# Loading keys' weights first, values in five units, logits in column groups, new instruction orders in a gated cross-attention and expert kernel

### Which function is being tuned?

```python
def _L0_xattn_ref(query, key, value, ..., key_padding_mask, attn_mask, Wq, bq, Wk, bk, Wv, bv, Wo, bo):
    ...
    q = (query @ Wq.T + bq).reshape(B, T, H, D).transpose(0, 2, 1, 3)
    k = (key @ Wk.T + bk).reshape(B, S, H, D).transpose(0, 2, 1, 3)
    v = (value @ Wv.T + bv).reshape(B, S, H, D).transpose(0, 2, 1, 3)
    scores = jnp.einsum('bhtd,bhsd->bhts', q, k) * scale + attn_mask[None, None, :, :]
    scores = jnp.where(pad, -jnp.inf, scores)
    probs = jax.nn.softmax(scores, axis=-1)
    out = jnp.einsum('bhts,bhsd->bhtd', probs, v)
    return out.transpose(0, 2, 1, 3).reshape(B, T, E) @ Wo.T + bo

def _L0_ffn_ref(x, shared_up, shared_down, routed_up, routed_down, router_w):
    ...
    shared = einsum(gelu(xt @ shared_up), shared_down)
    probs = jax.nn.softmax(xt @ router_w.T, axis=-1)
    topk_p, topk_i = jax.lax.top_k(probs, TOP_K)          # TOP_K = 4
    gate = zeros_like(probs) with topk_p at topk_i
    act = gelu(einsum('th,reh->tre', xt, routed_up)) * gate[:, :, None]
    return shared + jnp.einsum('tre,rhe->th', act, routed_down)

x = x + tanh(g_xattn) * _L0_xattn_ref(_layernorm(x), ctx, ctx, ..., fside_SxS2, Wq, ...)
x = x + tanh(g_ffn) * _L0_ffn_ref(_layernorm(x), shared_up, ..., router_w)
```

### What was edited?

The load of the joint weights of keys and values is split. The keys' half and the first 412 columns of the context are issued ahead of x, the values' half behind x. Values are made from 128-row chunks of the flattened 1232 context rows, two chunks to a unit, in five units, in place of one 77-row chunk per batch, two to a unit, in eight units; the scratch in DRAM becomes one row of 272 floats per context row. The router's logits are computed transposed: the router weights, padded from 16 to 32 columns, are the stationary operand, and the four token tiles go to four column groups, each with 128 moving columns; ScalarE copies the result to SBUF (R), TensorE transposes it back (RT), and VectorE goes on from there. All numbers of `DUE` are new, so the orders of all engines and the dealing of banks change.

```diff
-V_UNITS = B // BPG
+V_ROWS = 2 * P
+V_UNITS = -(-CTX // V_ROWS)
...
+RW = P // TILES
...
     "PE": {
-        "K": (708, 848, 1249, 1735, 4696, 9503,),
-        "V": (988, 1949, 2253, 2426, 2643, 2890, 3234, 3473,),
+        "K": (807, 947, 2287, 2427, 2567, 2707,),
+        "V": (1175, 1694, 1867, 2114, 2921,),
...
-        "R": (7408, 11290, 14980, 18885, 22819, 30774, 36285, 46706,),
+        "R": (7251, 11070, 15004, 18260, 22065, 30220, 36131, 41894,),
+        "RT": (7603, 11220, 15154, 18516, 22299, 30952, 36267, 42513,),
...
     "SP": {
-        "XIN": (0, 1672, 4318, 9961, 14094, 17976, 24471, 26730,),
+        "XIN": (0, 2389, 3703, 10170, 14002, 17683, 23449, 25326,),
...
-        "VOUT": (1630, 2638, 3520, 3562, 4234, 4276, 4696, 5662,),
+        "VOUT": (1750, 2434, 2911, 5791, 6790,),
...
-        v_scr = dram("v_scr", [V_UNITS, S, 2 * E])
+        v_scr = dram("v_scr", [CTX, E + D])
...
-        w_rt = sb("w_rt", [P, C * N_ROUTED])
+        w_rt = sb("w_rt", [P, C * RW])
...
+        lg_t = bv_b[:, 0:P]
...
+        def value_chunks(i):
+
+            return [(r0, min(P, CTX - r0), j) for j, r0 in enumerate(range(V_ROWS * i, min(V_ROWS * (i + 1), CTX), P))]
...
             def store_values(i):
                 wait_free(sp, ("V", (i,)))
-                sp.dma_start(v_scr[i], v_st[0:S, i % VB, :]).then_inc(v_stored[i % VB], 16)
+                for r0, n, j in value_chunks(i):
+                    sp.dma_start(v_scr[r0:r0 + n, 0:E], v_st[0:n, i % VB, j * E:(j + 1) * E]).then_inc(v_stored[i % VB], 16)
...
-                sp.wait_ge(v_stored[i % VB], 16 * (i // VB + 1))
-                v_b = v_scr[i][:, j * E:(j + 1) * E].rearrange("s (c d) -> s c d", c=C)
+                for i in range(b * S // V_ROWS, (b * S + S - 1) // V_ROWS + 1):
+                    sp.wait_ge(v_stored[i % VB], 32 * (i // VB + 1))
+                v_b = v_scr[b * S:(b + 1) * S, 0:E].rearrange("s (c d) -> s c d", c=C)
...
             sp.dma_start(b_qk[:, :], bqk).then_inc(bias_in, 16)
+            sp.dma_start(w_kv[:, 0, :], wkvT[:, 0:C * E]).then_inc(wk_in, 16)
+            sp.dma_start(ctx_t[:, :, 0:KW[0]], ctxT[:, :, 0:KW[0]]).then_inc(ctx_in, 16)
             load_x(0)
-            sp.dma_start(w_kv.rearrange("p a n -> p (a n)"), wkvT).then_inc(kv_in, 16)
-            sp.dma_start(ctx_t[:, :, 0:KW[0]], ctxT[:, :, 0:KW[0]]).then_inc(ctx_in, 16)
+            sp.dma_start(w_kv[:, 1, :], wkvT[:, C * E:]).then_inc(wv_in, 16)
...
+            def take_logits(n):
+                u = ("R", (n,))
...
+                wait_full(act, u)
+                nc.scalar.activation(lg_t[:, :], bank(u)[:, 0:P], ACT.Copy).then_inc(bank_free[BANK[u]], 1)
...
             def shift_logits(n):
-                u = ("R", (n,))
-                lg = bank(u)[:, 0:TILES * N_ROUTED].rearrange("p (t n) -> p t n", t=TILES)
+                u = ("RT", (n,))
+                lg = bank(u)[:, 0:P].rearrange("p (t n) -> p t n", t=TILES)[:, :, 0:N_ROUTED]
...
             def values(i):
...
-                for j in range(2):
-                    b = 2 * i + j
-                    mm = whole(bank(u)[0:S, j * E:(j + 1) * E],
-                               [(ctx_t[:, c, b * S:(b + 1) * S], w_half(w_kv, 1, c, 0, E)) for c in range(C)])
+                for r0, n, j in value_chunks(i):
+                    mm = whole(bank(u)[0:n, j * E:(j + 1) * E],
+                               [(ctx_t[:, c, r0:r0 + n], w_half(w_kv, 1, c, 0, E)) for c in range(C)])
...
-                for t in range(TILES):
-                    mm = whole(bank(u)[:, t * N_ROUTED:(t + 1) * N_ROUTED],
-                               [(x2_t[:, c, t * P:(t + 1) * P], w_rt[:, c * N_ROUTED:(c + 1) * N_ROUTED])
-                                for c in range(C)])
+                for c in range(C):
+                    for t in range(TILES):
+                        mm = nc.tensor.matmul(bank(u)[RW * t:RW * t + RW, 0:P], w_rt[:, RW * c:RW * c + RW],
+                                              x2_t[:, c, t * P:(t + 1) * P], start=c == 0, stop=c == C - 1)
                 mm.then_inc(bank_full[BANK[u]], 1)
+
+            def transpose_logits(n):
+                u = ("RT", (n,))
+                refill(u)
+                wait_free(pe, ("R", (n,)))
+                nc.tensor.transpose(bank(u)[:, 0:P], lg_t[:, :], ident[:, :]).then_inc(bank_full[BANK[u]], 1)
```

More of the change, by code:

```diff
@@ L90 @@
 TABLE_STEPS = 18
+RW = P // TILES
 DUE = {
     "PE": {
[42 rows of a table removed]
-        "TURN": (23453, 23563, 24620, 24664, 24895, 25265, 25401, 26054, 26098, 26516, 26560, 26784, 27605, 28005,
[9 rows of a table removed]
-        "DOWN": (24090, 24708, 25031, 25170, 25537, 25867, 26142, 26421, 27174, 27649, 27818, 28464, 28677, 29283,
[4 rows of a table removed]
[43 rows of a table added]
+        "TURN": (23337, 23554, 23690, 24091, 24322, 24458, 24923, 25195, 25239, 25752, 25796, 26197, 26710, 26754,
[9 rows of a table added]
+        "DOWN": (23826, 24135, 24502, 24689, 24828, 25283, 25378, 25657, 25840, 26333, 26520, 26615, 27873, 27968,
[4 rows of a table added]
@@ L154 @@
     },
     "ACT": {
[L156 to L161, removed]
[15 rows of a table removed]
-        "REXP": (7688, 11600, 15248, 19225, 23199, 31086, 36551, 47001,),
@@ L178 @@
-        "U": (7946, 8134, 12036, 12224, 15582, 15770, 19559, 19838, 23331, 23604, 31319, 31507, 37254, 38309, 47414,
-            47581,),
-        "DU": (49843, 51440, 51708, 52055, 52402, 52923, 53096, 53443, 53964, 54137, 54658, 54831, 55178, 55525,
-            55959, 56219,),
-        "TURN": (23664, 23777, 24692, 24749, 24967, 25337, 25473, 26126, 26183, 26588, 26645, 26856, 27677, 28176,
[9 rows of a table removed]
-        "DOWN": (24383, 25154, 25660, 26265, 27467, 28457, 29438, 30084, 31234, 32128, 32680, 34436, 35392, 36082,
-            36869, 37409, 38603, 38977, 40465, 41435, 41978, 42620, 42990, 43364, 44319, 44961, 45596, 45970, 46690,
-            47720, 48311, 48681, 49225, 50257, 50713, 51267,),
+        "K": (975, 1115, 2730, 2790, 3394, 3928,),
@@ new lines @@
+        "XT": (1175, 1233, 3336, 3454, 4886, 4944, 11527, 11585, 15138, 15196, 19340, 19398, 24856, 25093, 28833,
+            28948,),
+        "Q": (1549, 1722, 4607, 4672, 6772, 6837, 11893, 12066, 15734, 15892, 19711, 19884, 26999, 27172, 30820,
+            31873,),
+        "EXP": (2394, 2850, 3512, 3720, 4044, 4399, 5002, 5210, 5621, 5829, 6093, 6564, 7216, 7456, 7742, 7950, 9010,
[16 rows of a table added]
+        "REXP": (7722, 11507, 15466, 18680, 22609, 31144, 36652, 42679,),
+        "U": (8452, 8640, 12305, 12551, 15486, 15674, 18700, 18888, 22890, 23078, 30592, 30885, 37229, 38014, 43052,
+            43112,),
@@ new lines @@
+        "DU": (46951, 47907, 48442, 51124, 51297, 51644, 52165, 52338, 52685, 53206, 53379, 53726, 54160, 54420,
+            54941, 55114,),
+        "TURN": (23409, 23626, 23762, 24204, 24394, 24530, 25036, 25267, 25324, 25824, 25881, 26269, 26782, 26839,
[9 rows of a table added]
+        "DOWN": (24119, 24625, 24951, 25501, 26133, 26643, 28572, 28657, 30507, 31059, 32070, 32853, 33817, 35305,
+            35390, 35883, 37088, 38816, 40162, 40754, 41511, 42079, 42453, 43496, 44264, 44726, 45096, 45470, 46455,
+            47046, 47595, 48182, 49210, 49628, 49998, 50416,),
@@ L195 @@
     },
     "DVE": {
[3 rows of a table removed]
-        "MASK": (1267, 4578, 7364, 12148, 16114, 18842, 22722, 30207,),
-        "ROWS": (1033, 2245, 9357, 13676, 17479, 24274, 26572, 32658,),
[9 rows of a table removed]
-        "MAX": (2100, 2526, 2684, 3065, 3305, 3381, 4678, 4990, 5555, 5833, 6195, 6318, 6764, 6998, 7241, 7464, 9281,
[14 rows of a table removed]
-        "GATE": (7716, 11740, 15316, 19293, 23243, 31242, 36707, 47159,),
-        "IDX": (8898, 12368, 15769, 19853, 23680, 31732, 37871,),
-        "W": (8647, 8820, 12704, 12796, 16418, 16897, 20778, 21055, 24118, 24666, 31992, 32109, 39150, 39872, 47988,
-            49486,),
@@ L230 @@
-        "DW": (50361, 50523, 51795, 51883, 52174, 52262, 52489, 52577, 52665, 53063, 53306, 53394, 53637, 53725,
-            53813, 53901, 54454, 54542, 54630, 54718, 54961, 55204, 55447, 55535, 55778, 56021, 56109, 56197, 56306,
-            56394, 56482, 56570,),
-        "TABLE": (20198, 38216,),
-        "STAGE": (22822, 23100, 23945, 24488, 24923, 25059, 25575, 25639, 26082, 26450, 26514, 26812, 27559, 28276,
[4 rows of a table removed]
-        "DOWN": (24831, 25293, 25990, 26702, 27832, 28587, 30307, 30394, 31572, 32340, 33099, 34866, 35882, 36177,
-            37347, 37784, 38882, 39668, 41314, 41713, 42297, 42715, 43402, 44054, 44594, 45224, 45705, 46373, 47009,
-            47815, 48406, 49003, 50026, 50618, 51135, 51535,),
@@ L242 @@
-        "SUM": (44149, 44375, 44681, 45011, 46160, 46518, 46788, 47547, 48726, 49090, 49296, 50206, 50754, 50980,
-            51296, 52019, 52753, 52908, 53151, 53482, 53989, 54144, 54299, 54806, 55049, 55292, 55623, 55866,),
+        "V": (1376, 1925, 2068, 3047, 3942,),
```

(119 more changed lines are left out.)

### What did one profiled run look like?

One profiled execution on the slowest core, in us unless ns is written; L12 is line 12 of the kernel. 1 busy time (PEld: TensorE's weight loads), 2 busy tenths in 40 slices (PEclk: granted clock), 3 DMA queues, 4 the chain that ended last, 5 costly groups with the idle time before them and its releaser, 6 DMA issues.

```text
span 584.8 us, 12112 instructions
## 1 busy us (share of the span) xinstructions
PE 540.2 (92%) x3636; PEld 443.5 (76%) x3636; DVE 403.5 (69%) x1290; ACT 370.2 (63%) x971; POOL 279.2 (48%) x287
## 2 busy tenths in 40 slices
PE   4899799999999995997999999999899899999997
PEld 2467778777886874887889788888799798886665
DVE  2485785998796996674488554667644569676997
ACT  1374797668875683964488999877586346442111
POOL 2000100755717337037675577767777766765000
PEclk9999899999999998899999999999999999999999
DMA  6226933547525519488765654677965998983773
GB/s 223 84 31 162 330 80 81 156 119 234 143 68 192 150 47 153 108 275 256 223 191 151 195 161 151 190 231 155 246 173 159 315 324 270 301 305 106 303 240 115
DMA packets 97975, 108.16 MB, mean 185 GB/s; under 512 B 42724, under 2 KB 85228, under 8 KB 97240
## 3 DMA queue, kind: packets, MB, share of 16 engines
q1 hardware_dynamic: 85624, 77.88, 46.7%
q0 software_dynamic: 12288, 29.51, 14.7%
HBM read 56.29 MB, written 48.55 MB: 179 GB/s over the span
## 4 chain that ended last, share of the span: by engine, by line
PE 60%; SPq 10%; ACT 9%; DMA 8%; DVE 5%; issue 4%; POOL 3%; another core or an unknown queue 2%; DVEq 0%; POOLq 0%; ACTq 0%
PE bank L1275 37%; PE bank L1497 7%; SPq L592 5%; PE bank L1449 4%; ACT soft L774 4%; PE bank L1351 4%; PE bank L1471 3%; DMA x_in<-in_x 3%; POOL ys L1248 3%; SPq L581 2%; PE bank L1339 2%; DMA ys<-x_res 2%; DMA soft<-ys 1%; DVE st L896 1%
## 5 line engine op out<-in xcount | busy, mean ns | idle before, releaser
L1248 POOL DMA_INDIRECT ys<-y_sb,early x144 | 145.1, 1007 | 65.7 <-issue 38.7
L1238 POOL DMA_INDIRECT xs<-xrow,slot x112 | 111.3, 993 | 98.3 <-DVE slot L1065 66.4
L774 ACT ACTIVATE soft<-soft,nmx 128x77 f32<-128x77 f32 x512 | 132.7, 353 | 17.6 <-DVE nmx L945 17.4
L1275 PE MATMUL bank<-v_blk,soft 128*128 128x136 f32 x640 | 82.4, 286 | 4.5 <-DMA v_blk<-v_scr 3.2
L1275 PEld LDWEIGHTS bank<-v_blk,soft 128*128 128x128 f32 x640 | 79.0, 195 | 8.3 <-issue 4.4
L1275 PE MATMUL bank<-x_t,w_up 128*128 128x128 f32 x576 | 75.0, 277 | 2.6 <-DVE w_up L1155 2.6
L1275 PEld LDWEIGHTS bank<-x_t,w_up 128*128 128x128 f32 x576 | 71.8, 192 | 5.6 <-issue 3.9
L1497 PE MATMUL bank<-w_ffn,hid 128*128 x288 | 74.1, 387 | 1.0 <-issue 0.6
L1230 POOL TENSOR_TENSOR rstd<-ve,neg_half 128x2 f32<-128x2 f32 (+1 forms) x24 | 20.2, 844 | 93.4 <-DVE ve L903 93.2
L936 DVE SCALAR_TENSOR_TENSOR soft<-bank,am_b 128x308 f32<-128x308 f32 x128 | 54.6, 469 | 8.7 <-PE bank L1339 4.3
L1155 DVE COPY w_up<-w_ffn 128x256 f32 x144 | 39.3, 316 | 30.7 <-PE bank L1275 21.6
(11 more groups left out here) (113 smaller groups left out, 807.4 us busy)
## 6 DMA issues: line engine op xcount, KB each, us to landing
early<-xs SPq DMA_DIRECT2D x144, 129.0 KB, 2.6
soft<-ys SPq DMA_DIRECT2D x28, 640.0 KB, 6.5
xrow<-xrow SPq DMA_DIRECT2D x28, 384.0 KB, 4.0
xs<-in_pad SPq DMA_DIRECT2D x34, 129.0 KB
x_in<-in_x SPq DMA_DIRECT2D x8, 512.0 KB, 4.3
w_ffn<-in_wffn SPq DMA_DIRECT2D x1, 4096.0 KB, 13.7
ys<-x_res SPq DMA_DIRECT2D x7, 512.0 KB, 4.5
out_rows<-xn SPq DMA_DIRECT2D x28, 128.0 KB
```

The lines of the kernel that those rows point to most:

```text
L774: last = nc.scalar.activation(s, s, ACT.Exp, bias=nmx[:, r, HPC * c + h:HPC * c + h + 1])
L1238: nc.gpsimd.indirect_dma_start(xs[s][:, :], bass.IndirectOffsetOnAxis(ap=slot[:, n % 2, t, k:k + 1], axis=0), xrow[:, n % 2, t, k, :], Non ...
L1248: nc.gpsimd.indirect_dma_start(ys[s][:, :], bass.IndirectOffsetOnAxis(ap=xg[:, q % XG, b, E:E + 1].bitcast(U32), axis=0), y_sb[:, q % YR, ...
L1275: mm = nc.tensor.matmul(dst, lhs, rhs, start=k == 0, stop=k == len(pairs) - 1)
```

### How long did it take before?

| what | value |
|---|---|
| time, median of 3 runs | 595.84 us (591.95 to 596.55) |
| the profiled execution's own time | 586.62 us |
| span of the profiled execution | 584.8 us |
| PE busy | 540.2 us (92%), 3636 instructions |
| DVE busy | 403.5 us (69%) |
| ACT busy | 370.2 us (63%) |
| POOL busy | 279.2 us (48%) |
| chain that ended last | PE 60%, SPq 10%, ACT 9%, DMA 8%, DVE 5%, issue 4%, POOL 3% |

### What happened to the run time?

New time over old: 0.963, so faster.

The changed kernel took 571.47 us (568.94 to 574.61) where the kernel before took 593.89 us (591.09 to 596.55) beside it; the ratio is 0.963 with a 95% interval of 0.955 to 0.970. Ratios and verdicts leave out single runs that took over 1.5% longer than the fastest run of the same kernel.

The account below looks back on a forecast made before the run. TensorE was taken to bound the kernel, busy 540.21 of 585 us. About 13 us of shed work plus 1 us from loads, less about 3 us hidden, gave 11 us: from 595.84 to 585 us, range 575 to 595 us.

Parts of the forecast that it names:

- the new orders: I count them as nothing: All engines' lists: the same large waits stay possible, and new orders may fill or open a hole; counted as nothing.
- the hole at 200 to 240 us: TensorE busy only 32.30 of 40 us there; another such hole was part of the slower case, about 603 us.
- The size of the shed work: TensorE's values and logits: 5.7 us less for values, 7.3 us less for logits with transposes, together about 13 us.
- The column groups do overlap: Router logits on TensorE: four column groups should overlap as the scores' row groups do, 15.0 us becoming about 6.5 us.
- The 3 us held back for hiding: Whole kernel: of the 13 + 1 us gained, about 3 us hide behind other engines.
- SyncE's queue: First 60 us: the chain runs through SyncE's issue queue, 10% of the whole chain, so shorter values buy little there.
- The router's longer way is hidden between groups: Router: the ScalarE copy and the transpose lengthen its way, but between groups that is hidden; no cost in time given.
- The loads: 3 us earlier at the start, 1 us at the end: Kernel start: first key product about 3 us earlier than 8.35 us; x lands later, so 1 us counted.

### Why was the prediction right in its direction and too small by half?

The forecast was 585 us, 11 us faster: 13 us less work on TensorE, 1 us from the loads, 3 us of it hidden, and nothing from the new orders. The kernel became 22 us faster, 571.5 us.

**The main cause is the new orders, which the forecast left out, together with the shed work.** With the values' and logits' work put back on TensorE but the new orders and the new steps kept, the kernel took 577.29 us, 0.981 of the kernel before beside it (0.974 to 0.988): 11 us faster. That is the orders, with the steps they are laid out for. Taking that work away in the new orders brought 0.963 and 0.965, about 10 us more. That is the shed work. Each ratio carries about 0.7% either way, so the split is good to some 5 us. It also depends on the path: all of the new code in the old orders, its router steps set in by hand, ran at 1.010, so with that code the new orders are worth some 27 us.

**The failed step: "the new orders: I count them as nothing."** They were worth 11 us. The lists fix when each engine comes to each step, and an engine that stands at a step holds up all that is behind it in its list. The forecast itself named the hole at 200 to 240 us and said the orders could fill or open one; it then gave this a price of zero because its sign was not known. A bound was at hand: TensorE was idle for 584.8 - 540.2 = 44.6 us in the trace of before, and part of that was open to another order. In the traces of the kernels with the new orders TensorE was idle for 36.8 to 39.8 us in four and 45.4 us in one (the changed kernel's first). In the old orders it was idle for 44.6 to 47.2 us with the router's steps as before, and for 53.3 to 57.6 us with the new router steps set in by hand. The hole itself was not closed: TensorE waits there for 4.4 to 9.1 us in the traces with the new orders, and for 7.2 us in the kernel before. The new orders also leave ScalarE 30 table loads where it had 36, 7.7 us less of its work. Which of the moved steps bring the 11 us, and whether the table loads are among them, was not isolated and stays open.

**The size of the shed work was right.** Values went from 15.3 to 9.6 us as forecast; logits with their transposes from 15.0 to 7.4 us, forecast 7.7. TensorE's busy sum fell by 12.8 us, forecast 13. The column groups do overlap: an instruction lasts 279 ns, but 128 of them take 5.2 us, 0.04 us each, some seven at a time, where each took 0.12 us before, some two at a time. The page "TensorEngine Tiling (Array Packing)" of the Trainium skill says, under Key Properties, that different tiles can run weight loads and matmuls in parallel; the trace agrees by these numbers.

**The 3 us held back for hiding came out about right, in the new orders.** Of the 13 us of work, about 10 reached the end, as forecast, though with the 5 us of doubt above this can be luck. In the old orders it was otherwise. Half of the contraction of values and logits left out of the kernel before, its orders untouched, took 10.6 us off TensorE's busy time and 11.6 us off the time; the new value units and loads alone, with 24 matmul instructions fewer, took nothing off that can be measured. So TensorE's work lies on the path there too, but how much of it hides depends on the orders and on what comes with the change. The forecast's reason, that the chain of waits gives SyncE's queue much of the first 60 us, does not settle this: the chain names one way back from the end, and does not say that work beside it is free.

**"The router's longer way is hidden between groups" was right only in the new orders.** With only the logits changed in the old orders, the kernel took 1.1% longer than before in spite of the cheaper matmuls: VectorE waited 12.1 us for the transposed logits, before 5.4 us for the logits. In the changed kernel this wait is 4.9 us. That the wait is what cost the time is not shown: with the logits' old matmuls in the new orders VectorE waited 9.0 us at the same place, and the kernel still ran at 0.974. Nor did moving four router steps to later places help; it made the kernel 2% slower still. All of the new code together in the old orders was 1.0% slower than the kernel before. So code and orders don't add up as two separate changes.

**The loads: 3 us earlier at the start, 1 us at the end, were forecast.** The first key product started 1.0 us earlier in the first trace (7.4 against 8.35 us) and 1.8 us in the second, though in three more traces with the old load order it started at 7.2 to 7.6 us. With the old load order put back into the changed kernel it ran at 0.967, no different from 0.963 and 0.965. In the new orders this part of the change does nothing that can be measured.

**Why the first two traces hid half of the gain.** The profiled execution of the kernel before took 586.62 us, while its timed runs took 591 to 597 us; that of the changed kernel took 574.61 us, while its median is 571.5 us. Compared with each other they show the 12.8 us of work and the same idle time, 44.6 and 45.4 us, as if the orders had done nothing.

### What carries over to other kernels?

Where every engine works through a fixed list, a change of the lists is a term of its own: look at the idle time of the busiest engine for a bound on what it can give back (here 44.6 us, against a gain of about 11 us), and don't set it to zero because its sign is open. A cheaper form of a step that adds a hop over other engines can lose all that it saves unless the lists are laid out for it: here the cheaper logits, with their copy and transpose, cost 7 us in the old orders, while in the new ones their matmuls alone were worth 5 to 6 us, the copy and transpose being there either way. Undo the parts of such a change one at a time inside both sets of orders, since one side alone tells the wrong story, and compare several traces of a kernel before reading a difference of some 7 us of idle time off two of them.

### What did the runs show of the hardware?

A wait costs TensorE more than its own length. In the kernel before, eight instructions of the projection, alike in form, took 1.89 us at 204 us, and 3.72 us at 234 us, right behind a wait of 7.21 us (start, length, what, wait before it):

```profile
204.22 1.89 PE L1275 MATMUL bank<-w_qo,o_t 128*128 128x256 f32 x8
...
234.17 3.72 PE L1275 MATMUL bank<-w_qo,o_t 128*128 128x256 f32 x8 [7.21 <-ACT o_t L787]
```

The granted clock was 1.00 from 204 to 206 us and 0.53 from 234 to 238 us. The Trainium skill's page "TensorE: Matmul & The Clock Gate", in the section What's actually happening, gives the clock two levels, 1.2 and 2.4 GHz. The trace agrees: 3.72 us is 1.97 times 1.89 us. What this adds up to over a kernel the means don't tell: with the same 3620 instructions TensorE was busy for 535.5 us at a mean clock of 0.974 in the old orders and 527.9 us at 0.985 in the new ones, but also for 527.4 us at 0.980 in the changed kernel's first execution.

In-order lists show at the point of the wait. "Perfetto Trace Analysis" of the Trainium skill, section Tensor Engine Instruction (MATMUL, LD_WEIGHTS), says that ScalarE, VectorE and GpSimd take their instructions strictly in order. The 12.1 us for which VectorE stood at the transposed logits, with softmax steps behind them in its list, fit with that; whether those steps could have run earlier was not tested.
